# Two halves of a transformer block on one core: another order of turns on all engines

**Profiler page.** How to read it: one execution, slowest core, us unless ns; L and a number is a source line. 1 busy time by engine, 2 the same in 40 slices (tenths; PEclk the granted TensorE clock), 3 DMA queues, 4 the chain that set the end, 5 groups by cost and what they waited for, 6 DMA issues and landing times.

```text
span 399.8 us, 5229 instructions; the slowest of 8 cores (394.0 to 399.8 us)
## 1 busy us (share of the span) xinstructions
PE 336.4 (84%) x1880; PEld 268.6 (67%) x1880; DVE 281.6 (70%) x532; ACT 182.5 (46%) x311; POOL 194.5 (49%) x146
## 2 busy tenths in 40 slices
PE   2889999993412456969999999999999999999995
PEld 2646888771201134448688888888888888888885
DVE  3429988868999989896687874675476566656653
ACT  1265264567544335242656544534353353545330
POOL 1565169224424722760560201535576668567582
PEclk9999999987565658787999989989999999999999
DMA  7973000600000001100211303151546643546003
GB/s 201 291 74 112 0 2 0 212 26 1 2 0 0 0 0 16 17 1 0 18 16 35 124 2 102 48 171 40 178 149 177 195 163 64 187 145 185 0 2 105
DMA packets 33445, 30.59 MB, mean 77 GB/s; under 512 B 22354, under 2 KB 25452, under 8 KB 33420
## 3 DMA queue, kind: packets, MB, share of 16 engines
q1 hardware_dynamic: 31620, 27.32, 24.7%
q10 hardware_dynamic: 1800, 2.94, 2.5%
HBM read 28.51 MB, written 1.74 MB: 76 GB/s over the span
## 4 chain that ended last, share of the span: by engine, by line
PE 65%; DVE 22%; POOL 3%; ACT 3%; issue 3%; DMA 2%; ACTq 0%; DVEq 0%; POOLq 0%
PE bank_A L737 11%; PE bank_B L737 11%; PE bank_C L751 6%; PE bank_D L751 6%; PE bank_D L625 6%; PE bank_B L651 4%; PE bank_C L611 3%; PE bank_B L598 3%; PE bank_A L598 3%; PE bank_D L579 2%; DVE arena L1120 2%; DVE mx L1114 2%; DMA att_w<-in_att_w 2%; DVE arena L1219 2%; PE bank_C L579 2%
## 5 line engine op out<-in xcount | busy, mean ns | idle before, releaser
L1373 POOL TENSOR_TENSOR u_lo<-arena,u_hi 128x512 fp32r<-128x512 f32 x34 | 49.0, 1449 | 30.3 <-ACT u_hi L922 30.2
L1250 DVE TENSOR_TENSOR w_lo<-raw_w,w_hi 128x768 fp32r<-128x768 f32 x34 | 44.2, 1305 | 26.9 <-ACT w_hi L896 26.8
L1367 POOL TENSOR_TENSOR arena<-arena 128x512 f32<-128x512 f32 x32 | 44.3, 1395 | 36.0 <-DVE arena L1266 36.0
L922 ACT ACTIVATE u_hi<-arena 128x512 fp32r<-128x512 f32 x34 | 21.3, 631 | 67.5 <-DVE arena L1278 67.4
L625 PEld LDWEIGHTS bank_D<-vals,arena 128*128 128x128 f32 (+1 forms) x320 | 40.5, 197 | 2.8 <-ACT arena L771 1.4
L771 ACT ACTIVATE arena<-bank_C 128x512 f32<-128x512 f32 (+1 forms) x48 | 24.8, 523 | 36.6 <-PE bank_C L611 36.5
L625 PE MATMUL bank_D<-vals,arena 128*128 128x51 f32 (+3 forms) x320 | 40.9, 273 | 0.7 <-ACT arena L771 0.7
L1353 POOL TENSOR_TENSOR arena<-arena 128x512 f32<-128x512 f32 x16 | 22.8, 1425 | 38.1 <-ACT arena L801 38.1
L1278 DVE SCALAR_TENSOR_TENSOR arena<-arena,bank_B 128x512 f32<-128x512 f32 x34 | 23.3, 685 | 25.5 <-POOL arena L1367 20.5
L1301 POOL TENSOR_TENSOR rstd<-var_eps,neg_half 128x4 f32<-128x4 f32 x8 | 8.6, 1073 | 60.9 <-DVE var_eps L959 60.9
L1266 DVE SCALAR_TENSOR_TENSOR arena<-arena,bank_A 128x512 f32<-128x512 f32 x34 | 23.0, 680 | 9.2 <-ACT arena L913 9.2
(11 more groups left out here) (165 smaller groups left out, 885.3 us busy)
## 6 DMA issues: line engine op xcount, KB each, us to landing
raw_w<-in_moe_w SPq DMA_DIRECT2D x34, 384.0 KB, 4.9
arena<-comb_rows SPq DMA_DIRECT2D x16, 512.0 KB, 5.0
raw_w<-in_ff_w ACTq DMA_DIRECT2D x4, 512.0 KB, 7.0
att_w<-in_att_w SPq DMA_DIRECT2D x6, 256.0 KB, 5.4
xin<-in_x SPq DMA_DIRECT2D x4, 256.0 KB, 7.3
out<-xr SPq DMA_DIRECT2D x4, 256.0 KB, 2.3
v_rows_scratch<-v_keys SPq DMA_DIRECT2D x4, 154.0 KB
v_rows<-v_rows_scratch SPq DMA_DIRECT2D x8, 72.0 KB, 2.8
```

The lines of the kernel that those rows point to most:

```text
L1250: nc.vector.tensor_tensor(st.w_lo[:, n % SPLIT_SLOTS, :], st.raw[:, n % RAW_SLOTS, :], st.w_hi[:, n % SPLIT_SLOTS, :].bitcast(F32), ALU.su ...
L1367: nc.gpsimd.tensor_tensor(st.m_tanh[:, n % 2, :], st.m_tanh[:, n % 2, :], st.comb_b[:, c % 2, j, :], ALU.mult).then_inc(st.u_ready, 1)
L1373: nc.gpsimd.tensor_tensor(st.u_lo[:, n % 2, :], st.m_t[:, n % 2, :], st.u_hi[:, n % 2, :].bitcast(F32), ALU.subtract).then_inc(st.ulo_read ...
```

**Old kernel.**

| what | value |
|---|---|
| time of 3 runs | 399.86, 413.47, 416.41 us |
| the profiled execution's own time | 401.55 us |
| span of its slowest core (all cores) | 399.8 us (394.0 to 399.8) |
| granted TensorE clock, mean of each core | 0.910 to 0.916 |
| TensorE matmul busy | 336.4 us, 84% |
| VectorE busy | 281.6 us, 70% |
| GpSimd busy | 194.5 us, 49% |
| ScalarE busy | 182.5 us, 46% |

**Reference program.**

```python
x = x + xattn0(layernorm(x), ctx)      # 16 heads of 16, softmax over 77 keys
x = x + ffn0(layernorm(x))             # int8-like activations, ternary weights
x = x + xattn1(layernorm(x), ctx)
x = x + moe1(layernorm(x))             # 16 experts of width 128 and a shared one, top 4
...
h = bit_linear(x, w1)                  # 256 -> 1024
h = depthwise_conv1d(h)                # 3 taps along the sequence
h = silu(h)
return bit_linear(h, w2)               # quantised by the maximum of each row of h
...
h = silu(einsum('td,eid->tei', xf, w1)) * einsum('td,eid->tei', xf, w3)
y = einsum('tei,edi,te->td', h, w2, comb)
```

**Change tried.** The five strings of turns are replaced by others of the same lengths. Each holds as many zeros and ones as are needed for all pieces of both streams; the order within one stream stays as it was. No instruction, buffer or semaphore is changed.

```diff
 TURNS = {
-    "sp": "01010100011100000000111010101001011100110111001110111001100",
-    "pe": "0011001010101010101011010000001001110000000010100001001011001010000001010011111111111110001101110100"
-           "1100011111101011000100000010010000000000000011111100001001100110010001110111101000110000011011110011"
-           "1111111011101001110111110110000100110100100011100010111010111010100001111101100011111001101010101101"
-           "10011110010110111101000101100",
-    "act": "0000110110110010110100000000101011000100011100110111110010010001000000010000000110000111001110111110"
-           "1111111111110001010101000000000010111000110011010100010101101011111110101110011100110001010010010011"
-           "0001001101111001110101001010110110100111011010111000111100101111000111111001010010",
-    "dve": "0001110100001011011010001000100000000000110001000000100010111100011100000110000111111000000000110010"
-           "1101000010111000001001110111110001100100001010101101010011100000001000101010000010101011010100111111"
-           "1101000010101111000011011111111100101111100010000000110111100110011110001100001111111001001111111101"
-           "1100000000000000011110111100010011111011111011101010000111110011010011010011010111010110011011100110"
-           "10101101011101101010110111000101010",
-    "pool": "0101010000000100000001000010111001001101001111111001001000000100101110101011001101010110101101110010"
-            "1101101101101001010",
+    "sp": "01010010010010100001101100010101110111010011100111001011100",
+    "pe": "0001101010010110100101100010000101110000000011010101001110000100010000010001111111111110010110110011"
+           "1000011111101011001000000001010000000000011110100100010011011000101110010010111000010100011011110011"
+           "1111111011101010011111110110000010011010101001010010111100111010010010110111010110011110001110011101"
+           "10100111011011010111000110100",
+    "act": "0000111100110011001000010010101011010000000101110111111000100010000000010000000101000011111011110101"
+           "1111111111111000010101000000000011011000110011101000100111001011111110101110101001110001010001010101"
+           "0010011100111001101110001001110111000111110100101101101111001011000111001110110010",
+    "dve": "0001101100000011111010000100100000000010010001010010100010101010100000000100101111111000000000110011"
+           "0110000111010000010110101111010000011100010011001100001100100001001011000110000011010110011000111110"
+           "1011100101001100111100011111111101011111000001000000111011101010101010011101000111111010001111111010"
+           "0000000000001011011110111100001001111111111011111000010011100101110110100011001101101011001111100101"
+           "11011010111000110111001011011001010",
+    "pool": "0101010010000000000001000010111000101101001111101101001000000100110101101100010111011001110101011101"
+            "0101110011010110010",
 }
```

**Estimate beforehand.** VectorE was taken to bound the feed-forward stretch from 80 to 200 us; a fifth of its 18.5 us of gaps, 3.7 us, off 399.9 us gave 396.2 us. Predicted 396 us, range 389 to 407 us.

**Outcome.** Change in run time: -0.88%.

The kernel with the new turns took 396.52, 396.70 and 396.86 us, the kernel before beside it 399.45, 399.86, 400.41 and 401.20 us. The ratio is 0.9912, with a 95% interval of 0.9883 to 0.9941: 3.5 us less. Executions in which one die's cores showed a much lower clock are left out of every comparison here, for both kernels.

A forecast was written before the change was run, and what follows sets the result against it.

The forecast's parts named there:

- about 3.7 us, so 396.2 us: Feed-forward, 80 to 200 us: 3.7 us of VectorE's gaps leave the path, taken from the lowest earlier time, 399.9 us.
- the fifth of the gaps: Feed-forward, 80 to 200 us: about a fifth of VectorE's 18.5 us of gaps, 3.7 us, comes off the path.
- a few tenths elsewhere: Outside the feed-forward stage: the new turns move the time by a few tenths of a us either way.
- busy time cannot fall, only the gaps: Whole kernel: turns are only permuted and every instruction stays, so only gaps between instructions can shrink, or new ones arise.
- each big maximum holds VectorE for 3.7 us: Feed-forward: four big maxima of 3.7 us, 14.7 us in all, cannot be split by an order of turns.
- no order helps from 200 to 360 us: From 200 to 360 us TensorE has hardly any gaps (busy 39.62 of the first 40 us), so order gains nothing.
- three more stalls of TensorE and 408 us: Attention and experts: turns put before late operands stall TensorE three more times, like its 2.7 us wait, costing 8 us.

**Why the prediction was right, and which of its steps missed.**

The main cause of the 3.5 us: the new order of stream 0's feed-forward brings every stage behind it forward (2.2 us in the mean of the cores' spans, 397.2 to 394.9), because fewer VectorE pieces on its path meet GpSimd's instructions and fewer gaps are left. Together with the new order of the first attention this reaches the slowest core. With both of these stretches changed and all else as before the ratio was 0.9916, that of the whole change 0.9912; with the feed-forward alone it was 0.9964, with the first attention and the experts but not the feed-forward 1.0002.

That the two stretches make the whole of it is shown only within the intervals. The four executions of before beside the whole change average 400.2 us, the 57 beside the other kernels 401.1 us. Against the latter the whole change gains 4.4 us and the two stretches 2.8 us, so the other turns may add more than a few tenths.

- Predicted: about 3.7 us, so 396.2 us. Right in sum: 396.7 us and a ratio of 0.9912. The stretch was right too: the lead arises between 104 and 124 us, in the feed-forward, where VectorE bounds the kernel. That the size agrees so well is luck: the fifth of the gaps was taken from no row, and the sum is made up otherwise than forecast.
- Predicted: all of it from the feed-forward, a few tenths elsewhere. This is the term that was mis-sized. The feed-forward's turns alone gave 1.4 us of device time. The other 2 us came only when the first attention's turns were added, a stretch that the prediction had named only as a danger.
- Why the two pay together: the device time is that of the slowest core. In the kernel before, 50 of 456 cores had a granted clock of 0.906 or less and ended at 399.2 us, the others at 396.9; without them the slowest core of an execution would be 0.6 us earlier (399.3 to 398.7). With the feed-forward's turns alone, 18 of 80 cores were like that, at 397.4 us against 394.2, and were the slowest in 9 of 10 executions; without them the slowest would be 2.4 us earlier (397.7 to 395.3). In the kernels that had the new first attention, 168 cores in all, none was like that. In the traced executions, five of the 48 cores with the old first attention fall to half clock from about 46 us on, for 7 to 10 us, and are 1.7 to 3.5 us behind the median of their kernel's other cores at about 104 us; 20 more have only spells of 3.4 us between 69 and 83 us. Of the 32 with the new one none falls before 85 us. Four of the five traced cores with so low a mean clock are among those with the long spell.
- How far that goes is argued, not shown. With both stretches changed, the slowest core came to 396.6 us, not to 395.3: a core can be late at full clock as well, as the slowest one traced was (2.2 us behind the median of the others at 105 us). And with the first attention's and the experts' turns but not the feed-forward's, no core of 72 had the low clock either, yet the slowest ended at 399.1 us, against 399.3 before.
- Predicted: busy time cannot fall, only the gaps. This failed. VectorE's busy time fell from 281.6 to 273.1 us with the same instructions. A VectorE instruction that starts while GpSimd runs one may last until that ends: the 128 x 4 scaling took 1.23 us before and 0.23 after, a 128 x 512 multiply-add 0.74 or 1.76 us. The order of turns decides which of them meet. Most of this fall buys no time, though. In the median core it is 8.3 us; the feed-forward's turns alone bring 1.0 us of it, and those of the first attention and the experts, without the feed-forward's, 4.6 us at a ratio of 1.0002. On the profiled cores 2.6 us (44.2 to 41.6) are in the splitting of the experts' weights, mostly beside a TensorE that has no gaps.
- Predicted: a fifth of VectorE's 18.5 us of gaps. The 18.5 us were those of the slowest core; from 80 to 200 us the median core had 16.6 us of gaps and has 14.7. Where the lead arises there was far less: from the transposes of stream 1's quantised input to those of stream 0's next layer norm, 51.1 us before and 48.4 now in the median core, VectorE's gaps fell from 3.4 to 1.7 us and its busy time from 47.6 to 46.7. So gaps are about two thirds of the lead, shorter instructions one third. That one link is not enough was seen when two pieces of the other stream were put behind the chain of scales and nothing else was changed: the chain was faster by 1.8 us, pieces behind it then met GpSimd, the next block started 1.7 us later, and the ratio was 1.0001.
- Predicted: each big maximum holds VectorE for 3.7 us. That is a mean of two shapes: on core 3 of before the two longer ones take 5.4 us and the two shorter ones 1.9 us each. The four together, 14.7 us, did not change, as forecast.
- Predicted: no order helps from 200 to 360 us. This held: the experts' turns, added to the feed-forward's, gave 0.9978, no better than the 0.9964 without them.
- Predicted as the way to a slower kernel: three more stalls of TensorE and 408 us. They did not come: its waits for rounding were 10.0 us and are 10.6.

The half clock at 171 to 185 us, which five cores of the kernel before show and none of after, looked like the cause and was not: with the new turns of only the middle (from the end of stream 0's feed-forward to its last layer norm) it was gone from all eight traced cores, and the ratio was 1.0000.

Open: why a core falls to half clock at 46 us in the old order of the first attention and others on the same order do not, and which of the turns there prevents it; TensorE was busy for 6.9 of the 7 us before 47 us and for 10.0 of the 10 us behind it on the four cores with the longest spells. No turn of that stretch was tried by itself, and neither was the first attention without the experts.

**What to carry to other kernels.**

When only the order changes, look at the durations too: list the same instruction's shortest and longest time, and see what ran beside the long ones. A fall of an engine's busy time counts only in the stretch where that engine sets the pace: of 8.3 us here about 1 us lay there. With several cores the time is a maximum: compare the spread and the clock of all cores over many executions, as a change can leave the mean core alone and still pay. Parts of a reordering need not add up, so try them in pairs before one is named the cause.

**What was not expected.**

A 128 x 4 operation of VectorE that lasted 1.23 us, until GpSimd's instruction ended, in place of 0.23 us. And cores that run the same program on their own data, with no exchange, differ by up to 8 us in one execution (391.7 to 399.8, with the new turns in the feed-forward and the experts): four of the five slowest-clocked cores traced spent some 10 us at half clock early on, while TensorE's records show it busy for 10.0 of 10 us.
